# Audio-tower layer on one core: expert slots found by one-hot matmuls in one column group instead of four, and the q write moved behind the broadcast of the inverse sums

## The chip, the cores and the metric

The kernel runs on one NeuronCore of a Trainium2 chip. The metric is the device time of one launch in microseconds (us). TensorE (PE) is granted one of two clock levels, 1.2 or 2.4 GHz; the profile writes them as 0.5 and 1.0.

## The reference, cut to what matters

One layer in float32 over 32 clips of 188 tokens (T = 6016), 256 wide:

```python
h = conv_and_layernorm(x)                    # two frames to one token
h = h + attention(layernorm(h))              # 16 heads, scores times a decay, softmax, W_o
scores = softmax(layernorm(h) @ gate.T).T    # 16 experts x 6016 tokens
topk_weight, topk_idx = top_k(scores, 752)   # each expert takes its 752 best tokens
h = h + scatter_add(expert(xg[topk_idx]) * topk_weight) + shared(layernorm(h))
```

The change touches two places: the traffic of the attention stage, and the step that turns each expert's selection into a list of 752 token numbers.

## The kernel before, in words

The kernel has these stages, one after the other, with all engines meeting between them: convolution and layer norm; attention over 32 clips ("batches"); gate scores and token table; the shared feed-forward network with the threshold search beside it; the selection; the 16 experts.

**Attention.** Every engine runs the same sequence of bodies `batch(b, par)` for b = -3 to 33, unrolled at both ends and a loop of two bodies between. SyncE (SP) is only a DMA queue here; its body is `spread_halves`. q and k of a batch are computed on TensorE in halves (a high and a low float16 part) in the layout of the projection, written to DRAM (`q_halves`, `k_halves`) and read back in the layouts the score matmuls want. One body of SP issues, in this order: six reads of q for batch b+2 (`QD`, after `q_out` says that this batch's q has landed in DRAM), six reads of k (`KX`, after `k_out`), six reads of q for b+1 (`QX`), one write of the inverse softmax sums of b-1 (`inverse_sums`), six reads of k (`KD`), **one write of q of b+3** (after `ql_ready`, line 448, issued at L422), **four reads that spread the inverse sums over the heads** (`RD`, after `rs_out`, L456), and one write of k of b+3 (after `kl_ready`). `ql_ready` and `kl_ready` come from GpSimd (L530), which computes the low parts. GpSimd's `divide` (L552) multiplies the head outputs by `RD`; the product goes through L556 and L530 to the output projection on TensorE (L1360). The scores of batch b+2 begin on TensorE (L1257) in the sixth of the eight head steps of body b and wait there for `s_in`; the turned scores (L1282) wait for `st_in` at the start of body b+1.

**Selection.** For each expert the kernel has the rank of every chosen token. A rank is split into a = rank // 32 (24 values) and b = rank % 32. Tokens lie as 94 partitions by 64 columns. For four experts at a time (a "quarter", q = 0 to 3), VectorE (DVE) writes one-hot tables: `BO` (32 tables of b, L1148), `AO` (24 tables of a, L1150) and those times the token number (L1153); ScalarE (ACT, L644) scales the other half by the partition number. TensorE then multiplies, for each expert and each of 64 columns, a stationary operand of 94 rows by 32 columns (`BO`) with a moving operand of 48 columns (`AO`), and the 64 products accumulate in PSUM (L1485). Both operands are strided by 512 bytes. Experts of one quarter write to PSUM partitions 0, 32, 64 and 96, that is, they use the four 32-column groups of the array in turn. `BO` and `AO` have two buffers: DVE's quarter q waits for TensorE's quarter q-2 (`hot_used`). At the end DVE joins the two halves of the token number (L1158, L1159) and copies them into `IDX` (L1164, sixteen copies), all engines meet, and GpSimd gathers the first expert's tokens.

Of the kernel before, what the change touches and what calls it, by code (L numbers as in the profile page):

```python
# [17 lines left out]
ALU = mybir.AluOpType  # L18
# [4 lines left out]
HT = S // 2  # L23
# [3 lines left out]
E, CAP = 16, 2 * T // 16  # L27
# [9 lines left out]
NJ = CH // HT  # L37
SLOT_A, SLOT_B = 24, 32
SLOT_TILES = 6
# [55 lines left out]
def build(nc, x_t, conv_w, conv_b, gamma, beta, wq, wk_t, wv_t, wo, w_down, w_up_k, w_up_v, gate, s_g, s_u, s_d,  # L95
# [3 lines left out]
    q_dram, k_dram = (nc.dram_tensor(f"{n}_halves", (B, 2, 2, 128, S), F16) for n in ("q", "k"))  # L99
# [3 lines left out]
    with ctx:  # L103
        def sb(name, shape, dt=F32):
            return ctx.enter_context(nc.sbuf_tensor(name, shape, dt))

        def sem(name):
            return ctx.enter_context(nc.semaphore(name))

        PSUM = ctx.enter_context(nc.psum_tensor("psum", [128, 8 * 512], F32))  # L110
        bank = [PSUM[:, 512 * i:512 * (i + 1)] for i in range(8)]
# [51 lines left out]
        QS, KS2 = at2(4 * S, F16), at2(4 * S, F16)  # L163
# [34 lines left out]
        at5 = Place()  # L198
        QE = 4
# [3 lines left out]
        at5 = Place(search_end)  # L203
# [1 line left out]
        CGT, CEQ, NEED, LASTC, OFF = at5(1), at5(1), at5(1), at5(1), at5(1)  # L205
        SLI, SAI = at5(8 * 128, I32), at5(8 * 128, I32)
        A16, B16, TH16 = (at5(8 * 128, F16) for _ in range(3))
        I32T, ILOW = (at5(E // QE * SLOT_A) for _ in range(2))

        HW = H[:, :, :].rearrange("p t n -> p (t n)")  # L210
        AO = [HW[:, i * 24 * QC:(i + 1) * 24 * QC].bitcast(F16) for i in range(2)]
# [1 line left out]
        IDX = sb("slot_tokens", [128, E, SLOT_TILES], I32)  # L213
# [35 lines left out]
        def split3(hi_a, lo_a, hi_b, lo_b):  # L249
# [11 lines left out]
        q_done, qf_ready, ql_ready, k_done, kf_ready, kl_ready = (  # L261
            sem(n) for n in ("q_done", "qf_ready", "ql_ready", "k_done", "kf_ready", "kl_ready"))
# [3 lines left out]
        q_out, k_out, o_out, od_in, sums_in, rs_out, rd_in = (  # L266
            sem(n) for n in ("q_out", "k_out", "o_out", "od_in", "sums_in", "rs_out", "rd_in"))
# [8 lines left out]
        def valid(b):  # L276

            return not isinstance(b, int) or 0 <= b < B

        def at_least(eng, sem_, count):  # L280

            if not isinstance(count, int) or count > 0:
                eng.wait_ge(sem_, count)
# [5 lines left out]
        def batches(eng, body):  # L289

            for b in range(-3, 2):
                body(b, b % 2)
            with nc.Fori(1, B // 2 - 2, engines=bass.OrderedEngineSet([eng.engine]), head_slot={eng.engine: 0}) as i:
                body(2 * i, 0)
                body(2 * i + 1, 1)
            for b in range(B - 4, B + 2):
                body(b, b % 2)
# [66 lines left out]
        def hold(eng):  # L364

            eng.sem_inc(passed, 1)

        @block.sync
        def _(sp):
# [38 lines left out]
            def read(blocks, dense, dram, c, lows, par, landed):  # L408
                for h2 in range(2):
                    for r in range(3):  # L410
                        p = h2 * KR + r * HD
                        if blocks is not None:
                            dst = blocks[par][p:p + HD, :].rearrange("p (a n) -> p a n", n=CW)[:, :, h2 * HS:h2 * HS + S]
                        else:
                            dst = dense[par][p:p + HD, :].rearrange("p (a n) -> p a n", n=S)
                        sp.dma_start(dst, rows(dram, c, h2, lows[r])).then_inc(landed[par], 16)  # L416

            def write(dram, c, halves, low_ready, landed):
                if valid(c):
                    sp.wait_ge(low_ready, c + 1)  # L420
                    hold(sp)
                    sp.dma_start(dram[c, :, :, :, :].rearrange("l c p n -> p (l c) n"), halves.rearrange("p (m n) -> p m n", m=4)).then_inc(landed, 16)  # L422

            def spread_halves(b, par):
                c = b + 2
                if valid(c):
                    if isinstance(c, int) and c < 2:
                        sp.wait_ge(blanks_in, 16 * 9)
                    sp.wait_ge(q_out, 16 * c + 16)
                    hold(sp)  # L430
                    at_least(sp, s_done, HP * (c - 1))
                    hold(sp)
                    read(QD, None, q_dram, c, (0, 1, 0), par, s_in)
                    sp.wait_ge(k_out, 16 * c + 16)
                    hold(sp)
                    read(None, KX, k_dram, c, (0, 0, 1), par, s_in)
                if valid(b + 1):
                    at_least(sp, st_done, HP * b)
                    hold(sp)
                    read(None, QX, q_dram, b + 1, (0, 1, 0), 1 - par, st_in)  # L440
                c = b - 1
                if valid(c):
                    sp.wait_ge(sums_inverse, c + 1)
                    hold(sp)
                    sp.dma_start(r_dram[:, :].rearrange("h (q n) -> (h q) n", q=4), RS[0:64, :]).then_inc(rs_out, 16)
                if valid(b + 1):
                    read(KD, None, k_dram, b + 1, (0, 0, 1), 1 - par, st_in)
                write(q_dram, b + 3, QS, ql_ready, q_out)
                if valid(c):
                    sp.wait_ge(rs_out, 16 * c + 16)  # L450
                    hold(sp)
                    at_least(sp, on_ready, c)
                    hold(sp)
                    heads = r_dram[:, :].rearrange("(j g) n -> g j n", g=4)
                    for g in range(4):
                        sp.dma_start(RD[64 * (g % 2):64 * (g % 2) + 64, g // 2 * S:(g // 2 + 1) * S],  # L456
                                     heads[g].unsqueeze(1).broadcast_to((4, HD, S))).then_inc(rd_in, 16)
                write(k_dram, b + 3, KS2, kl_ready, k_out)
            batches(sp, spread_halves)
            meet(sp)  # L460

# [377 lines left out]
        def _(dve):  # L839
# [265 lines left out]
            step = Chain(dve, slots)  # L1105
# [35 lines left out]
            for q in range(E // QE):  # L1141
# [3 lines left out]
                bo = BO[par][0:HT, :].rearrange("p (b j w) -> p b j w", b=SLOT_B, j=NJ)  # L1145
                ao = AO[par][0:HT, :].rearrange("p (h a j w) -> p h a j w", h=2, a=SLOT_A, j=NJ)
                for b_ in range(SLOT_B):
                    last = nc.vector.tensor_scalar(bo[:, b_], quarter(B16, q), float(b_), None, ALU.is_equal)  # L1148
                for a_ in range(SLOT_A):
                    last = nc.vector.tensor_scalar(ao[:, 1, a_], quarter(A16, q), float(a_), None, ALU.is_equal)  # L1150
# [2 lines left out]
                nc.vector.tensor_tensor(ao[:, 0], ao[:, 1], quarter(TH16, q).unsqueeze(1).broadcast_to((HT, SLOT_A, NJ, 8 * QE)),  # L1153
                                        ALU.mult).then_inc(hot_ready, 1)
            dve.wait_ge(idx_done, 2)
            found = bank[0][:, 0:E // QE * 2 * SLOT_A].rearrange("p (q h a) -> p q h a", h=2, a=SLOT_A)
            low_ = ILOW.rearrange("p (q a) -> p q a", a=SLOT_A)
            step.link(nc.vector.tensor_copy(low_, found[:, :, 1]))  # L1158
            step.link(nc.vector.scalar_tensor_tensor(I32T.rearrange("p (q a) -> p q a", a=SLOT_A), found[:, :, 0], float(HT), low_, ALU.mult, ALU.add))  # L1159
            for ei in range(QE):  # L1160
                src = I32T[32 * ei:32 * ei + SLOT_B, :].rearrange("p (q m i) -> p q m i", m=SLOT_TILES, i=4)
                for i in range(4):
                    dst = IDX[32 * i:32 * i + 32, :, :].rearrange("p (q k) m -> p q k m", k=QE)[:, :, ei]
                    step.mark(nc.vector.tensor_copy(dst, src[:, :, :, i]))  # L1164
            meet(dve)

            dve.sem_inc(xgl_ready, 2)
# [47 lines left out]
        def _(pe):  # L1215
            mm = nc.tensor.matmul
            pe.wait_ge(summed, 1)
            for c in range(2):
                last = mm(bank[0][0:DL, 0:256], WDN[:, c * DL:(c + 1) * DL], WKT[:, c * 256:(c + 1) * 256], start=c == 0, stop=c == 1)
            last.then_inc(m1_done, 1)  # L1220
            pe.wait_ge(m1_copied, 1)
            for i, w_ in enumerate((WUK, WUV)):
                for c in range(2):
                    last = mm(bank[2 + i][:, c * 256:(c + 1) * 256], M1[0:DL, c * 128:(c + 1) * 128], w_[0:DL, :], start=True, stop=True)
# [4 lines left out]
            with pe.Fori(0, B // 4) as i:  # L1229
                for par in range(2):  # L1230
                    for j in range(2):
                        pe.wait_ge(xl_ready, 4 * i + 2 * par + j + 1)
                        xh, xl = XH[2 * par + j], XL[2 * par + j]
                        for qt in range(2):
# [4 lines left out]
                            n = 0  # L1239
                            for c in range(4):  # L1240
                                w = slice(W_CONV + c * D, W_CONV + (c + 1) * D)
                                x = slice(c * S + qt * HT, c * S + (qt + 1) * HT)
                                for a, w_ in split3(xh[:, x], xl[:, x], WH[:, w], WL[:, w]):
                                    last = mm(to, a, w_, start=False, stop=n == 11)
# [227 lines left out]
            for j in range(NJ):  # L1472
                last = nc.tensor.transpose(bank[4 + j // 4][0:HT, (j % 4) * 128:(j % 4 + 1) * 128], RANK[:, j * HT:(j + 1) * HT], ident)
            last.then_inc(slot_t_done, 1)

            for q in range(E // QE):
                par = q % 2
                pe.wait_ge(hot_row, q + 1)
                bo = BO[par][0:HT, :].rearrange("p (b w) -> p b w", b=SLOT_B)
                ao = AO[par][0:HT, :].rearrange("p (ha w) -> p ha w", ha=2 * SLOT_A)  # L1480
                for j in range(NJ):
                    for c in range(8):
                        for ei in range(QE):
                            col = j * 8 * QE + ei * 8 + c
                            last = mm(bank[0][32 * ei:32 * ei + 32, q * 2 * SLOT_A:(q + 1) * 2 * SLOT_A], bo[:, :, col], ao[:, :, col],  # L1485
                                      start=j + c == 0, stop=j + c == NJ + 6)
                last.then_inc(hot_used, 1)
            pe.drain().then_inc(idx_done, 2)
            meet(pe)
# [118 lines left out]
```

## Time and profile before

| | |
|---|---|
| time, three runs | 2143.69, 2147.39, 2147.61 us (median 2147.39) |
| profiled execution | 2143.69 us, its span 2141.9 us |
| TensorE busy | 1763.1 us, 82% of the span |
| VectorE, ScalarE, GpSimd busy | 1230.0, 908.1, 943.2 us |
| mean granted TensorE clock | 0.913 |
| attention, about 155 to 766 us | clock 0.97, DMA share 0.54 |
| selection, about 1189 to 1269 us | TensorE busy 26.4 of 80 us, clock 0.51 |

The span is from the first to the last instruction; 1.8 us of the profiled execution's own time lie outside it. An instruction group is named by engine and line, such as PE L1485. SPq is SyncE's DMA queue. Matmul durations include the latency through the array, so a stream of matmuls is paced by the distance between starts and not by the duration of one.

### The profile page before, as it was taken

How to read it: one execution, taken by the hardware profiler on the slowest of the kernel's cores; microseconds unless marked ns; L12 is line 12 of the kernel's file. 1: busy time of each engine (PE TensorE's matmuls, PEld its weight loads, DVE VectorE, ACT ScalarE, POOL GpSimd, SP SyncE). 2: the span in 40 equal slices, each digit the busy share in tenths (PEclk: the TensorE clock that was granted, in tenths of full speed). 3: DMA queues.
4: the chain of work that ended last, by engine and by line, in shares of the span. 5: the costliest groups of instructions: out<-in, count | busy, mean ns of one | idle time of the engine just before them, and what ended most of it. 6: DMA issues, size and time to landing. Idle time of an engine off the chain costs nothing.

```text
span 2141.9 us, 48763 instructions
## 1 busy us (share of the span) xinstructions
PE 1763.1 (82%) x15898; PEld 1280.2 (60%) x15898; DVE 1230.0 (57%) x3696; ACT 908.1 (42%) x1862; POOL 943.2 (44%) x921
## 2 busy tenths in 40 slices
PE   6957899999999845439999238999999999999997
PEld 5844566666666524327777235666666666666665
DVE  3875788888888843315555664444444444444442
ACT  3534556666666531113332144444444444444442
POOL 3851344444444320002222014666666666666666
PEclk9987999999999975559999558999999999999999
DMA  5614555555555511110000023333333333333312
GB/s 167 205 33 88 119 127 131 126 129 129 129 127 129 115 51 39 46 45 22 29 29 29 15 82 131 88 90 89 88 88 88 88 88 88 88 88 88 88 27 29
DMA packets 211857, 186.32 MB, mean 87 GB/s; under 512 B 157136, under 2 KB 192464, under 8 KB 205648
## 3 DMA queue, kind: packets, MB, share of 16 engines
q1 hardware_dynamic: 184912, 141.12, 24.8%
q0 software_dynamic: 26880, 44.36, 9.6%
q8 instruction: 38, 0.62, 0.1%
q14 instruction: 27, 0.22, 0.0%
HBM read 134.51 MB, written 50.44 MB: 86 GB/s over the span
## 4 chain that ended last, share of the span: by engine, by line
issue 33%; PE 20%; POOL 18%; DMA 12%; DVE 10%; SPq 3%; ACT 1%; POOLq 1%; DVEq 1%; PEld 0%; ACTq 0%; PEldq 0%
POOL arena L573 7%; DMA score_table<-arena 4%; DMA out<-hidden,arena 4%; POOL arena L599 4%; PE psum L1520 3%; POOL out L608 3%; DVE arena L981 3%; DVE psum L989 2%; PE psum L1360 2%; PE psum L1303 2%; PE psum L1257 2%; SPq L416 2%; PE psum L1325 2%; PE psum L1271 2%; PE psum L1537 1%
## 5 line engine op out<-in xcount | busy, mean ns | idle before, releaser
L573 POOL TENSOR_TENSOR arena<-arena 128x376 f16<-128x376 f32 x320 | 348.5, 1179 | 580.2 <-ACT arena L644 563.9
L1520 PE MATMUL psum<-arena,hidden 128*128 128x376 f16 x3072 | 503.2, 323 | 42.4 <-DVE arena L1192 41.5
L1520 PEld LDWEIGHTS psum<-arena,hidden 128*128 128x128 f16 x3072 | 296.5, 98 | 244.9 <-DVE arena L1192 62.8
L644 ACT ACTIVATE arena<-arena 128x376 f16<-128x376 f32 (+5 forms) x610 | 287.5, 474 | 59.4 <-DVE arena L1192 53.6
L1192 DVE SCALAR_TENSOR_TENSOR arena<-psum,arena 128x376 f32<-128x376 f32 x256 | 140.1, 547 | 281.3 <-ACT arena L821 186.9
L821 ACT ACTIVATE arena<-psum 128x376 f32<-128x376 f32 x256 | 123.7, 483 | 401.4 <-PE psum L1520 395.6
L981 DVE CUSTOM_DVE_ANT_0 arena<-psum,constants 128x188 f32<-128x188 f32 x768 | 227.9, 345 | 108.4 <-PE psum L1257 107.3
L644 ACT ACTIVATE arena<-psum 128x188 f32<-128x188 f32 (+8 forms) x467 | 173.8, 400 | 259.8 <-PE psum L1409 46.4
L1537 PE MATMUL psum<-hidden,arena 128*128 128x256 f16 (+1 forms) x2304 | 256.7, 273 | 15.3 <-POOL arena L573 15.3
L1537 PEld LDWEIGHTS psum<-hidden,arena 128*128 128x128 f16 (+1 forms) x2304 | 229.0, 103 | 39.8 <-POOL arena L573 18.4
L693 ACT ACTIVATE arena<-psum 128x564 f32<-128x564 f32 x256 | 164.0, 641 | 103.8 <-PE psum L1271 102.2
L608 POOL DMA_INDIRECT out<-hidden,arena x96 | 188.0, 1958 | 31.8 <-issue 20.8
L989 DVE TENSOR_TENSOR psum<-psum,constants 128x564 f32<-128x564 f32 x256 | 191.1, 746 | 6.9 <-PE psum L1282 6.9
L1174 DVE SCALAR_TENSOR_TENSOR hidden<-arena,hidden 128x1024 f16<-128x1024 f32 x96 | 186.9, 1949 | 6.7 <-ACT hidden L644 6.6
L530 POOL TENSOR_TENSOR arena<-arena 128x376 f16<-128x376 f32 x128 | 115.4, 901 | 169.4 <-ACT arena L644 163.9
L1446 PE MATMUL psum<-arena,weights_hi 128*128 (+1 forms) x512 | 128.6, 326 | 24.0 <-DVEq L1052 24.0
L1202 DVE TENSOR_SCALAR hidden<-psum,arena 128x256 f32<-128x256 f32 x96 | 45.0, 481 | 150.1 <-PE psum L1537 150.0
L1303 PE MATMUL psum<-arena 128*32 128x188 f32 (+1 forms) x2048 | 125.2, 332 | 4.6 <-ACT arena L693 0.8
L1257 PE MATMUL psum<-arena 96*128 96x188 f16 x768 | 108.0, 250 | 24.9 <-DVE arena L981 14.4
L1271 PE MATMUL psum<-arena 128*128 128x188 f16 x768 | 105.8, 246 | 25.9 <-DVE psum L989 20.1
L599 POOL DMA_INDIRECT arena<-token_table,arena x96 | 108.9, 1135 | 29.3 <-issue 14.0
L644 ACT ACTIVATE hidden<-arena 128x1024 f16<-128x1024 f32 x96 | 100.2, 1046 | 15.9 <-DMA arena<-e_g 14.8
(153 smaller groups left out, 2798.6 us busy)
## 6 DMA issues: line engine op xcount, KB each, us to landing
arena<-q_halves SPq DMA_DIRECT2D x384, 47.0 KB, 2.5
arena<-k_halves SPq DMA_DIRECT2D x384, 47.0 KB, 2.2
arena<-e_g SPq DMA_DIRECT2D x16, 1024.0 KB, 5.0
arena<-e_u SPq DMA_DIRECT2D x16, 1024.0 KB, 5.4
arena<-e_d SPq DMA_DIRECT2D x16, 1024.0 KB, 5.1
arena<-x_t SPq DMA_DIRECT2D x32, 376.0 KB, 3.5
weighed<-arena POOLq DMA_DIRECT2D x32, 376.0 KB, 4.0
token_table<-arena SPq DMA_DIRECT2D x8, 799.0 KB
```

The lines of the kernel that those rows point to most:

```text
L573: nc.gpsimd.tensor_tensor(dst, f, hi, ALU.subtract).then_inc(ready, 1)
L599: nc.gpsimd.indirect_dma_start(XG[par][0:n, m * ROW:(m + 1) * ROW], None, xtab[:, :], bass.IndirectOffsetOnAxis(ap=IDXG[par][0:n, m:m + 1] ...
L608: nc.gpsimd.indirect_dma_start(out[:, :], bass.IndirectOffsetOnAxis(ap=IDXS[par][0:n, m:m + 1], axis=0), EO[par][0:n, m * D:(m + 1) * D], ...
L644: return nc.scalar.activation(dst, src, ACT.Copy, scale=scale)
L693: nc.scalar.activation(PT[i % RING], TB[i % 2], ACT.Exp).then_inc(exp_done, 1)
L981: last = nc.vector.tensor_tensor_reduce(out=SC[t], in0=SB[t], in1=C[:, C_DECAY + t * S:C_DECAY + (t + 1) * S], scale=1.0, scalar=-3e38, op ...
L989: nc.vector.tensor_tensor(TB[j % 2], TB[j % 2], C[:, C_DECAY:C_DECAY + 3 * S], ALU.mult).then_inc(multiplied, 1)
L1174: nc.vector.scalar_tensor_tensor(WEL[par][:, c], WST[:, c], WSCALE, WEH[par][:, c], ALU.mult, ALU.subtract).then_inc(wl_ready[i], 1)
L1257: last = mm(SB[t], QD[cpar][0:2 * KR, i * CW + t * 128:i * CW + (t + 1) * 128], KX[cpar][0:2 * KR, i * S:(i + 1) * S], start=True, stop=True)
L1303: last = mm(OB[32 * k:32 * k + 32, :], V[cpar][p0:p0 + rows, v:v + 32], PT[a % RING][p0:p0 + rows, t * S:(t + 1) * S], start=n == 0, stop= ...
L1520: last = mm(bank[2 * (s % 2) + i][:, 0:CHUNK], w_, a, start=n == 0, stop=n == 5)
L1537: last = mm(bank[down_bank[m]][0:rows, 0:D], a, w_, start=n == 0, stop=n == 23)
```

## The change

Three edits. In `spread_halves` the write of q moves from before the four `RD` reads to behind them, right ahead of the write of k. In TensorE's selection loop the expert becomes the outer loop: each expert's 64 matmuls run one after another, and every expert writes to PSUM partitions 0 to 31, in columns of its own in bank 0 (experts 0 to 7) or bank 1 (8 to 15). On DVE the joining of the halves is done for each of the two banks on 32 partitions, and four copies of 32x96 elements take the place of sixteen of 32x24. The two scratch tiles grow to suit.

```diff
-        I32T, ILOW = (at5(E // QE * SLOT_A) for _ in range(2))
+        I32T, ILOW = at5(E * SLOT_A), at5(E * SLOT_A)
...
                 if valid(b + 1):
                     read(KD, None, k_dram, b + 1, (0, 0, 1), 1 - par, st_in)
-                write(q_dram, b + 3, QS, ql_ready, q_out)
                 if valid(c):
                     sp.wait_ge(rs_out, 16 * c + 16)
...
                                      heads[g].unsqueeze(1).broadcast_to((4, HD, S))).then_inc(rd_in, 16)
+                write(q_dram, b + 3, QS, ql_ready, q_out)
                 write(k_dram, b + 3, KS2, kl_ready, k_out)
...
-            found = bank[0][:, 0:E // QE * 2 * SLOT_A].rearrange("p (q h a) -> p q h a", h=2, a=SLOT_A)
-            low_ = ILOW.rearrange("p (q a) -> p q a", a=SLOT_A)
-            step.link(nc.vector.tensor_copy(low_, found[:, :, 1]))
-            step.link(nc.vector.scalar_tensor_tensor(I32T.rearrange("p (q a) -> p q a", a=SLOT_A), found[:, :, 0], float(HT), low_, ALU.mult, ALU.add))
-            for ei in range(QE):
-                src = I32T[32 * ei:32 * ei + SLOT_B, :].rearrange("p (q m i) -> p q m i", m=SLOT_TILES, i=4)
-                for i in range(4):
-                    dst = IDX[32 * i:32 * i + 32, :, :].rearrange("p (q k) m -> p q k m", k=QE)[:, :, ei]
-                    step.mark(nc.vector.tensor_copy(dst, src[:, :, :, i]))
+            for i in range(2):
+                src = bank[i][0:SLOT_B, 0:8 * 2 * SLOT_A].rearrange("p (e h a) -> p e h a", e=8, h=2)
+                low_ = ILOW[0:SLOT_B, i * 192:(i + 1) * 192].rearrange("p (e a) -> p e a", e=8)
+                step.link(nc.vector.tensor_copy(low_, src[:, :, 1]))
+                step.link(nc.vector.scalar_tensor_tensor(I32T[0:SLOT_B, i * 192:(i + 1) * 192].rearrange("p (e a) -> p e a", e=8), src[:, :, 0], float(HT), low_, ALU.mult, ALU.add))
+            for i in range(4):
+                src = I32T[0:SLOT_B, :].rearrange("p (e m i) -> p e m i", e=E, i=4)
+                step.mark(nc.vector.tensor_copy(IDX[32 * i:32 * i + 32, :, :], src[:, :, :, i]))
...
-                for j in range(NJ):
-                    for c in range(8):
-                        for ei in range(QE):
+                for ei in range(QE):
+                    e = QE * q + ei
+                    n = 0
+                    for j in range(NJ):
+                        for c in range(8):
                             col = j * 8 * QE + ei * 8 + c
-                            last = mm(bank[0][32 * ei:32 * ei + 32, q * 2 * SLOT_A:(q + 1) * 2 * SLOT_A], bo[:, :, col], ao[:, :, col],
-                                      start=j + c == 0, stop=j + c == NJ + 6)
+                            last = mm(bank[e // 8][0:SLOT_B, (e % 8) * 2 * SLOT_A:(e % 8 + 1) * 2 * SLOT_A],
+                                      bo[:, :, col], ao[:, :, col], start=n == 0, stop=n == 63)
+                            n += 1
                 last.then_inc(hot_used, 1)
```

## Rows read from the trace of the kernel before

**Rows 1.** Busy time in two stretches: the first and the fourth burst of the one-hot matmuls.
```profile
core 0: us, PE busy (x) PEld busy (x) DVE busy (x) ACT busy (x) POOL busy (x), PEclk, DMA share, GB/s
1229.40:1235.30 5.90, 5.74 (x256) 5.39 (x256) 5.41 (x17) 0.42 (x1) 0.00 (x0) 0.50 0.02 6
1262.80:1268.50 5.70, 5.61 (x256) 5.39 (x256) 0.00 (x0) 0.03 (x1) 0.00 (x0) 0.59 0.02 6
```

**Rows 2.** Timeline of SP's queue over two attention bodies: start, duration, line, transfer, count.
```profile
491.99 2.69 SPq L416 DMA_DIRECT2D arena<-k_halves  x6
...
501.99 0.43 SPq L422 DMA_DIRECT2D q_halves<-arena  x1
502.71 2.24 SPq L456 DMA_DIRECT2D arena<-inverse_sums  x4
505.68 0.41 SPq L422 DMA_DIRECT2D k_halves<-arena  x1
506.50 2.87 SPq L416 DMA_DIRECT2D arena<-q_halves  x6
...
523.74 0.41 SPq L422 DMA_DIRECT2D k_halves<-arena  x1
525.08 0.36 SPq L416 DMA_DIRECT2D arena<-q_halves  x1
```

**Rows 3.** The same timeline: the first and the last of 24 writes of q.
```profile
283.68 0.42 SPq L422 DMA_DIRECT2D q_halves<-arena  x1
...
701.14 0.42 SPq L422 DMA_DIRECT2D q_halves<-arena  x1
```

**Rows 4.** SP's waits from 280 to 720 us: total us, times, longest.
```profile
SPq L366 <- POOL arena L530: 26.4, 31, 1.4
```

**Rows 5.** DMA issues from 280 to 720 us: count, KB each, median us to landing.
```profile
arena<-k_halves SPq DMA_DIRECT2D x294, 47.0 KB, 2.2
...
q_halves<-arena SPq DMA_DIRECT2D x24, 188.0 KB, 3.4
...
k_halves<-arena SPq DMA_DIRECT2D x24, 188.0 KB, 3.4
```

**Rows 6.** TensorE's timeline at the first scores of the batch read in rows 2.
```profile
497.79 0.26 PE L1257 MATMUL psum<-arena 96*128 96x188 f16 x1
```

**Rows 7.** Selection, TensorE's timeline: the first and the fourth burst.
```profile
1229.42 5.86 PE L1485 MATMUL psum<-hidden,arena 94*32 94x48 f16 x256 [21.31 <-ACT hidden L644]
...
1262.89 5.63 PE L1485 MATMUL psum<-hidden,arena 94*32 94x48 f16 x256 [4.67 <-ACT hidden L644]
```

**Rows 8.** Selection, timelines of ScalarE and VectorE around the first quarters.
```profile
1223.95 5.42 ACT L644 ACTIVATE hidden<-hidden,constants 94x6144 f16<-94x6144 f16 x1 [47.67 <-DVE hidden L1153]
...
1223.78 4.41 DVE L1148 TENSOR_SCALAR arena<-arena 94x256 f16<-94x256 f16 x32
...
1235.33 4.42 DVE L1148 TENSOR_SCALAR arena<-arena 94x256 f16<-94x256 f16 x32 [0.49 <-PE psum L1485]
```

**Rows 9.** TensorE's timeline in short windows: the first four one-hot matmuls, then the first eight.
```profile
1229.42 0.29 PE L1485 MATMUL psum<-hidden,arena 94*32 94x48 f16 x4 [21.31 <-ACT hidden L644]
...
1229.42 0.37 PE L1485 MATMUL psum<-hidden,arena 94*32 94x48 f16 x8 [21.31 <-ACT hidden L644]
```

**Rows 10.** Attention, clock 1.0, two passes into one column group: the first, then both.
```profile
300.48 0.28 PE L1370 MATMUL psum<-constants,arena 128*8 128x128 f32 x1
...
300.48 0.39 PE L1370 MATMUL psum<-constants,arena 128*8 128x128 f32 x2
```

**Rows 11.** Gate scores, clock 0.5: two successive matmuls with 94 stationary columns.
```profile
930.82 0.23 PE L1397 MATMUL psum<-weights_hi,arena 128*94 128x16 f16 x1
930.90 0.23 PE L1397 MATMUL psum<-weights_lo,arena 128*94 128x16 f16 x1
```

**Rows 12.** VectorE's timeline at the end of the selection.
```profile
1268.61 0.26 DVE L1158 COPY arena<-psum 128x96 f32<-128x96 f32 x1 [11.23 <-PEq L1488]
...
1269.20 3.22 DVE L1164 CAST slot_tokens<-arena 32x24 int32<-32x24 f32 x16
```

## The prediction, made before the changed kernel was run

> **What bounds the kernel now.** I read the stages first (stretches of the span with TensorE's clock), then in attention the timeline of SP's queue, its waits and its landings, and in the selection the timelines of TensorE, ScalarE and VectorE.
>
> In attention TensorE is nearly always busy, and SP is nearly as full. One SP body issues 31 transfers. 24 q writes stand 417.46 us apart from first to last [rows 3], so a body takes 417.46/23 = 18.15 us. In the same 24 bodies SP waits 26.4 us for GpSimd's low parts [rows 4], 1.1 us a body; the rows show where: the four `RD` issues end at 504.95 and the k write starts only at 505.68 [rows 2]. The q write starts 0.35 us after what stands ahead of it and waits for nothing. So SP works 18.15 - 1.1 = 17.05 us a body, and its reserve is 1.1 us. The loads are not early either: the last k read of a batch is issued at about 494.3 and lands 2.2 us later [rows 2, 5], at 496.5; its first scores start at 497.79 [rows 6]. That slack is 1.3 us.
>
> In the selection nothing hides anything for long. A quarter costs VectorE 11.06 us (1223.78 to 1235.33 less the 0.49 of waiting), ScalarE then 5.42 us [rows 8], TensorE then 5.9 us [rows 7]. The sum of the two last, with the handing over, is about VectorE's time, so two buffers just suffice: VectorE waits for TensorE once, 0.49 us. All else in the kernel waits for this stage.
>
> **Part 1, the q write behind the `RD` reads.** Nothing is added or removed: 31 issues as before. The `RD` reads start 0.72 us earlier (502.71 - 501.99) [rows 2], and the inverse sums they need are in DRAM by then: that small write is issued ahead of six k reads, and six take 2.7 us [rows 2], longer than the 2.2 us in which a small transfer lands [rows 5]. The q write starts 2.5 us later, after the `RD` issues, just ahead of the k write. What is late next: the following body begins with the wait for this same q write to land (`q_out`), and that takes 3.4 us from its issue [rows 5]. Before, 506.50 - 501.99 = 4.5 us lay between, so the wait was free. Now only the q issue (0.43), some 0.15 of register work and the k write with the turn of the body lie between: 0.82 us in one body (505.68 to 506.50) and 1.34 in the other (523.74 to 525.08) [rows 2]. Unhindered, the q read would start 1.4 or 1.9 us after the q write; after a landing it starts at 3.4 + 0.25 = 3.65. The wait is 2.25 or 1.75, mean 2.0 us a body. Where SP still waits for `kl_ready`, q is landing meanwhile, so the new wait takes the place of the old 1.1 and isn't added to it.
>
> Behind the waiting instruction stand all reads of the next batches, `QD`, `KX`, `QX`, the sums and `KD`. TensorE's scores wait for them, and VectorE, ScalarE and GpSimd for TensorE. The wait depends only on SP's own write, so it can't shrink when the others get later. SP's body becomes 17.05 + 2.0 = 19.05 us against 18.15: +0.9 us for each of the 24 bodies between 280 and 720 us, less the 1.3 us slack once: 24 x 0.9 - 1.3 = **+20 us**. The bounds: the q write now follows the four `RD` reads into the same queue, so its landing may be longer; 4.0 us gives 1.5 x 24 - 1.3 = +35. With a landing of 3.0 us it is 0.5 x 24 - 1.3 = +11. If TensorE's loop swallows it whole, 0; and the `RD` reads 0.72 us earlier are worth at most 24 x 0.72 = -17. I take 3.4 because the k write, which follows the same `RD` reads closely today, lands in 3.4 us as well [rows 5].
>
> The Trainium skill ("DMA: Bandwidth & Descriptors", Anatomy of one DMA) says that most of a transfer's fixed 2 us is the receipt of the write, worst for HBM. By its fit 188 KB would land in 2.4 us, which would make the wait 1.0 us and this part nothing; the rows show 3.4 us, and the sum goes by them.
>
> **Part 2, one column group instead of four.** Count and shape stay: 4 x 256 matmuls, 32 stationary and 48 moving columns. Today four start together and the next four 0.08 us later (0.37 - 0.29) [rows 9], so one group has 83 ns per matmul and the stream 21 ns (5.86 us for 256). The clock is at its lower level, 1.2 GHz, where 48 columns take 40 ns and 32 columns of load 27 ns. Since four groups share each 83 ns, one group alone must lose; how much depends on whether a load hides behind the matmul ahead of it in the same group.
>
> The nearest row is the turn of the maxima: 8 stationary columns, moving 128, float32 in two passes, all in one 32-column group. The second pass starts 0.39 - 0.28 = 0.11 us after the first [rows 10]. At 2.4 GHz the stream alone is 2 x 128/2.4 = 107 ns, and with a load of 2 x 8 columns 113 ns. It speaks weakly for load plus stream. With 94 stationary columns the other picture stands: 80 ns between starts at 1.2 GHz [rows 11], which is 94/1.2 = 78, the load alone, the 13 ns of stream hidden. That is a matmul over the full width, not in a column group. I take the sum, (32 + 48)/1.2 = 67 ns, as the row of rows 10 is the one whose form is nearest. The bounds are 40 ns (all hidden) and 83 ns (today's group pace).
>
> Against this, the skill ("TensorE: Matmul & The Clock Gate", Back-to-back issue gap) gives N/1.2 for a cold array, 40 ns here; its section on packing small matmuls says that a load overlaps a running matmul only where the row groups differ, which would give the 67 ns. By the one the selection loses 9 us, by the other 30.
>
> A burst is then 255 x 67 + 260 ns for the last + about 0.3 us of standstill in a burst (5.86 us against 64 rounds of 83 ns and the last one's 0.26) = 17.6 us. That is more than half of VectorE's and ScalarE's time for two quarters, so TensorE never idles between bursts: quarter 0 runs 1229.42 to 1247.0, VectorE's quarter 2 waits for it and is ready for TensorE at 1263.6, before burst 1 ends at 1264.6; burst 2 ends at 1282, and quarter 3, begun by VectorE at 1264.6, is ready at 1281.1. So the end is 1229.42 + 4 x 17.6 = 1299.8 instead of 1262.89 + 5.63 = 1268.5 [rows 7]: **+31 us**. With 40 ns a burst is 10.8 us, VectorE and ScalarE rule again, and the end is at about 1278.5: +10. With 83 ns it is 4 x 21.8: +48.
>
> The clock: it stood at 0.50 in the first burst and rose only inside the fourth (0.59 mean) [rows 1]. The new bursts are longer and join up, but each matmul uses a quarter of the array's columns. If it rose after some 4.6 us, as in the fourth burst, a pair would cost 33 ns from there on, a burst 11.3 us, and the end come at +10. I leave it at the lower level, since three of four bursts of today's denser stream did.
>
> **Part 3, VectorE's copies.** Two instructions of 0.26 us on 96 elements become four on 192 (at most 0.52 each, by the fixed part about 0.36). Sixteen copies in 3.22 us, 0.20 each [rows 12], become four of 96 elements, 0.25 to 0.28. That is 3.8 us before and 4 x 0.4 + 4 x 0.28 = 2.7 after: **-1.1 us**, on the path, because all engines meet behind it (bounds -1.7 and 0).
>
> **Sum.** 2143.69 + 20 + 31 - 1.1 = 2193.6 against the profiled execution (span 2141.9 and 1.8 around it). That execution is the fastest of the three runs, 3.7 below their median; I place the forecast between, at **2196 us**.
>
> **Rivals.**
> - Selection cheap, attention as forecast: loads hidden in the group, or the clock rises. Rows 11 speak for it, rows 10 and 1 against. 2143.7 + 20 + 10 - 1 = 2173; 2176 by the median.
> - Attention absorbs the move, selection as forecast: q lands sooner than 3.4 us with nothing behind it, or TensorE's loop has slack that I don't see. Against it stand 1.1 us of reserve and 1.3 us of slack. +0 to +8, so 2174 to 2182.
> - Both cheap: 2150 to 2160.
> - Dearer: 83 ns a matmul, or a q landing of 4 us behind `RD`: 2210 to 2216.
> - Faster: the chain through GpSimd's multiply by `RD` sets the attention loop, and each body gains the 0.72 us. That is -17 at most, 2127. It decides only if the selection loses less than that, so below about 50 ns a matmul with hidden loads. Against it: SP's new wait lies in the same loop, and it is longer than the 0.72 us.
>
> **How the numbers follow.** This kernel's measurement can tell about 0.2%, 4 us, from no change. Forecast 0.42; selection cheap 0.20; attention absorbed 0.18; dearer 0.08; both cheap 0.07; faster 0.03; none to be seen 0.02. The range 2165 to 2214 leaves out both cheap, the two last, and the ends. Slower is 0.95, same 0.02, faster 0.03.
>
> **What would show it.** Body of SP about 19 us; the q read right after a wait of about 2 us, none left for `kl_ready`; TensorE waiting for the k and q reads once a body. Starts of L1485 67 ns apart, bursts of 17.6 us joined up, VectorE waiting some 12 us ahead of quarter 2; four casts at L1164's place. Wrong: starts 40 ns apart, a clock of 1.0 within the bursts, or SP bodies of 18.2 us.

## The result: 3.7% slower, and the profile after

| | before | changed |
|---|---|---|
| median | 2145.67 us (4 runs, 2143.69 to 2147.61) | 2225.35 us (4 runs, 2219.07 to 2228.68) |
| ratio | | 1.0368, 95% interval 1.0342 to 1.0394 |
| span of the profiled execution | 2141.9 us | 2224.9 us |

The forecast was 2196 us with a range of 2165 to 2214. The direction and both places were right; both terms were too small, and the measured time lies above the range. One of the four executions of attn_only, below, took 2267.02 us at a mean granted clock of 0.792, and it is left out of that comparison.

SP's timeline of the changed kernel over two bodies answers [rows 2]:

```profile
501.50 2.22 SPq L455 DMA_DIRECT2D arena<-inverse_sums  x4
504.07 0.42 SPq L422 DMA_DIRECT2D q_halves<-arena  x1
504.68 0.40 SPq L422 DMA_DIRECT2D k_halves<-arena  x1
508.76 2.84 SPq L416 DMA_DIRECT2D arena<-q_halves  x6
...
524.17 0.42 SPq L422 DMA_DIRECT2D q_halves<-arena  x1
524.78 0.41 SPq L422 DMA_DIRECT2D k_halves<-arena  x1
528.44 1.39 SPq L416 DMA_DIRECT2D arena<-q_halves  x3
```

After the k write nothing is issued for 3.7 us (505.08 to 508.76) and then for 3.25 us. The waits of the same queue say on what, against [rows 4]:

```profile
SPq L366 <- DMA q_halves<-arena: 58.5, 24, 3.3
SPq L366 <- POOL arena L530: 3.2, 5, 0.9
```

The wait for GpSimd, 26.4 us before, has nearly gone, and 2.4 us a body for q to land have come. TensorE now waits for the loads in every body (its waits from 280 to 760 us):

```profile
PE psum L1256 <- DMA arena<-k_halves: 34.9, 25, 2.7
```

The landings, against [rows 5]: q takes longer than before, and k too.

```profile
q_halves<-arena SPq DMA_DIRECT2D x25, 188.0 KB, 4.0
k_halves<-arena SPq DMA_DIRECT2D x24, 188.0 KB, 3.7
```

The q writes answer to [rows 3]; there are 23 bodies between these two:

```profile
288.58 0.41 SPq L422 DMA_DIRECT2D q_halves<-arena  x1
...
739.39 0.42 SPq L422 DMA_DIRECT2D q_halves<-arena  x1
```

(739.39 - 288.58)/23 = 19.60 us a body, against 18.15. SP's 17.05 us of work and its measured waits, (58.5 + 3.2)/24 = 2.6 us, give the same.

In the selection TensorE's timeline has one row for all four bursts, where before there were four with gaps between ([rows 7] shows the first and the fourth). The stretch below it (the columns are those of [rows 1]) gives the clock:

```profile
1267.40 85.53 PE L1486 MATMUL psum<-hidden,arena 94*32 94x48 f16 x1024 [21.31 <-ACT hidden L644]
```

```profile
1267.40:1353.00 85.60, 85.53 (x1024) 85.33 (x1024) 27.43 (x130) 16.27 (x3) 0.00 (x0) 0.50 0.01 2
```

(85.53 - 0.26)/1023 = 83.4 ns from start to start, at the lower clock from first to last. The stage begins its first burst 1267.40 - 1229.42 = 38.0 us later than before. That is nearly all attention's loss, though not to the microsecond: in sel_only below, whose attention is that of before, the first burst starts at 1231.95, 2.5 us later. The last matmul ends at 1352.93 instead of 1268.52, 84.4 us later: the selection adds 46.4. VectorE waits and then joins the halves; these rows answer to [rows 8] and [rows 12]:

```profile
1288.97 4.42 DVE L1148 TENSOR_SCALAR arena<-arena 94x256 f16<-94x256 f16 x32 [16.16 <-PE psum L1486]
...
1353.02 0.35 DVE L1159 COPY arena<-psum 32x192 f32<-32x192 f32 x1 [31.66 <-PEq L1490]
...
1354.54 1.03 DVE L1163 CAST slot_tokens<-arena 32x96 int32<-32x96 f32 x4
```

From the first copy (at 1353.02) to the end of the last cast it takes 2.55 us, against 3.81 before: -1.3. The sum, 38.0 + 46.4 - 1.3 = 83.1 us, is the difference of the spans, 83.0.

### The profile page after: what moved, and what is told of

Same layout as the page of the kernel before. It is cut to its first block, busy times and chain, and to the rows that moved or that the text cites. A ratio compares the mean times of both kernels' runs of the same rounds, so it can differ in the third digit from the quotient of the medians.

```text
span 2224.9 us, 48753 instructions
## 1 busy us (share of the span) xinstructions
PE 1832.0 (82%) x15898; PEld 1347.1 (61%) x15898; DVE 1226.0 (55%) x3686; ACT 909.1 (41%) x1862; POOL 946.0 (43%) x921
## 4 chain that ended last, share of the span: by engine, by line
issue 32%; SPq 17%; POOL 16%; DMA 15%; PE 10%; DVE 4%; PEld 4%; ACT 1%; POOLq 1%; DVEq 0%; PEldq 0%; ACTq 0%
SPq L416 13%; POOL arena L573 6%; DMA q_halves<-arena 4%; DMA score_table<-arena 4%; DMA out<-hidden,arena 4%; POOL arena L599 4%; PEld psum L1486 4%; PE psum L1522 3%; POOL out L608 3%; SPq L455 3%; PE psum L1539 1%; POOL hidden L508 1%; POOL arena L513 1%; DVE arena L981 1%; PE psum L1396 1%
## 5 line engine op out<-in xcount | busy, mean ns | idle before, releaser
L644 ACT ACTIVATE arena<-psum 128x188 f32<-128x188 f32 (+8 forms) x467 | 174.1, 400 | 267.9 <-PE psum L1408 46.4
L1256 PEld LDWEIGHTS psum<-arena 96*128 96x128 f16 x768 | 57.8, 99 | 105.4 <-issue 55.7
```

The source lines that it names most:

```text
L644: return nc.scalar.activation(dst, src, ACT.Copy, scale=scale)
L1256: last = mm(SB[t], QD[cpar][0:2 * KR, i * CW + t * 128:i * CW + (t + 1) * 128], KX[cpar][0:2 * KR, i * S:(i + 1) * S], start=True, stop=True)
```

## The experiments

### Each part alone

attn_only is the kernel before with only the move of the q write. sel_only is the kernel before with only TensorE's loop, DVE's copies and the two scratch tiles.

**attn_only.** 

> Only the move of the q write, the selection as before. Theory (SP's body is its work plus the wait for q to land, and it paces the stage): SP bodies of 19.6 us as in the changed kernel, no wait for GpSimd left, +36 to +39 us against before. Rival (the two parts act on each other, for example through the clock): clearly more or less than that, under +30 or over +45 us.

Measured: ratio 1.0166 (1.0145 to 1.0186), 2180.95 us against 2144.21, +37. SP waits 51.5 us for q in 22 bodies; its landing, from 280 to 720 us:

```profile
q_halves<-arena SPq DMA_DIRECT2D x23, 188.0 KB, 3.8
```

**sel_only.** 

> Only the selection edits, the order of SP's queue as before. Theory (83 ns for each matmul in one column group): 1024 starts 83 ns apart, TensorE's end of the selection 46 us later than before, the copies 1.4 us shorter, +43 to +46 us in all. Rival (the slow pace comes only with the changed attention stage): less than +35 us.

Measured: 1.0206 (1.0189 to 1.0223), 2189.43 us, +45. The burst of 1024 matmuls takes 85.53 us here too. 37 + 45 = 82 against 80 for both: within the noise of these runs (the interval of the first alone is some 4 us either way) the parts add up.

### What makes q late: distance, and what stands around it

```diff
-                write(q_dram, b + 3, QS, ql_ready, q_out)
...
                     for g in range(4):
+                        if g == 2:
+                            write(q_dram, b + 3, QS, ql_ready, q_out)
                         sp.dma_start(RD[...], ...)
```

**q_after_two_broadcasts.** 

> Selection as before; the q write stands behind two of the four broadcast reads instead of four, 1.1 us earlier in SP's queue. Theory (only the distance between the q write and the next q read counts, landing about 3.9 us): the wait shrinks by 1.1 us a body, bodies of 18.5 us, +8 to +16 us against before. Rival (a q write behind any broadcast read lands late, whatever the distance): bodies of 19 us and more, over +25 us.

Measured: 0.9994 (0.9984 to 1.0004), no difference from before. Both expectations were too high. SP's waits from 280 to 720 us:

```profile
SPq L366 <- POOL arena L533: 18.3, 24, 1.4
SPq L366 <- DMA q_halves<-arena: 6.2, 13, 0.8
```

Its q lands in 3.2 us, 0.6 to 0.8 sooner than with all four reads ahead. So issuing q 1.1 us earlier took away more than 1.1 us of wait, and what is left, 0.5 us in every second body, takes the place of a part of the wait for GpSimd. On the worth of an early broadcast this run says nothing: two of the four reads come earlier, but GpSimd's `divide` waits for all four (`rd_in`), and it waits as long as before (49.0 us against 49.2 from 280 to 720 us).

**gap_between_writes** puts two 4 KB reads between the q and the k write of attn_only.

```diff
                 write(q_dram, b + 3, QS, ql_ready, q_out)
+                at_least(sp, spare_in, 32 * (b + 3))
+                hold(sp)
+                for i in range(2):
+                    sp.dma_start(SPARE[16 * i:16 * i + 16, :], blank[16 * i:16 * i + 16, 0:128]).then_inc(spare_in, 16)
                 write(k_dram, b + 3, KS2, kl_ready, k_out)
```

> The q write behind all four broadcast reads as in the change, selection as before, and two small reads between the q and the k write, so that k follows 1.5 us behind q instead of 0.6. If it is the k write close behind that makes q land in 3.8 us instead of 3.4, q lands in 3.2 to 3.4 here. If it is the broadcast reads ahead of it, 3.8 stays. The bodies in either case 19 to 19.9 us.

Measured: one run, 2169.38 us against 2148.8 of before on that chip, +21 where attn_only lost 37, although SP issues more. SP's waits:

```profile
SPq L368 <- DMA q_halves<-arena: 22.3, 23, 2.1
```

and the landing:

```profile
q_halves<-arena SPq DMA_DIRECT2D x23, 188.0 KB, 3.2
```

A part of SP's timeline gives the distance of the two writes:

```profile
498.61 0.43 SPq L424 DMA_DIRECT2D q_halves<-arena  x1
499.24 0.81 SPq L463 DMA_DIRECT2D spare<-blank  x2
500.22 0.41 SPq L424 DMA_DIRECT2D k_halves<-arena  x1
```

All four broadcast reads are still ahead of q, and q lands in 3.2 us. So it was the k write, 188 KB started 0.6 us behind, that made it 3.8 to 4.0. With 1.6 us between the two writes it lands as early as where the order is that of before (3.4 us in [rows 5], 3.2 in sel_only, 3.5 at most). This is one execution, but q_after_two_broadcasts agrees: there k follows 2.1 us behind q, and q lands in 3.2 us as well.

### How much reserve SP has

The comment in the code below is not in the kernels.

```diff
                 write(k_dram, b + 3, KS2, kl_ready, k_out)
+                at_least(sp, spare_in, 32 * (b + 3))
+                hold(sp)
+                for i in range(2):       # 4 in four_idle_issues, with 64 * (b + 3) above
+                    sp.dma_start(SPARE[16 * i:16 * i + 16, :], blank[16 * i:16 * i + 16, 0:128]).then_inc(spare_in, 16)
```

**two_idle_issues.** 

> The kernel before with two added 4 KB reads into a spare tile at the end of every SP body, about 0.9 us of issuing. Theory (SP has 1.1 us of reserve a body and loses nothing before it is used up): within 4 us of before. Rival (each added issue delays the loads and so the scores at once): +0.9 us for 24 to 30 bodies, +20 us or more.

Measured: 1.0069 (1.0046 to 1.0092), +14 us. **four_idle_issues.** 

> The same with four added reads, about 1.8 us a body. Theory: 0.7 us a body beyond the reserve, bodies near 18.9 us, +12 to +20 us. Rival (SP does not pace the stage, the loss of the change comes from the late broadcast or from traffic): less than +5 us.

Measured: 1.0149 (1.013 to 1.0168), +32 us. SP's waits for GpSimd were 26.4 us in [rows 4]; in these two kernels, in this order:

```profile
SPq L368 <- POOL arena L536: 16.3, 22, 1.4
```

```profile
SPq L368 <- POOL arena L536: 4.7, 10, 1.4
```

Neither expectation held. With four added issues SP's queue does set the pace: hardly any other wait is left. But the reserve of 1.1 us can't be used up before it costs. By SP's timelines two added issues take 1.0 us of its time and four 2.0. The first 1.0 us took only 10 us out of the waits and cost 14; the second cost 18. TensorE's waits show the lateness at once. First two_idle_issues, where before there was no such wait in the same 440 us, then four_idle_issues, where the output projection's wait for GpSimd was 1.6 us before:

```profile
PE psum L1263 <- DMA arena<-k_halves: 9.0, 14, 1.2
```

```profile
PE psum L1366 <- POOL arena L536: 17.1, 21, 2.5
```

The second has the late broadcast in its path: GpSimd's wait for `RD` is 70.8 us there, against 49.2 before. That a late TensorE then makes `kl_ready` late too, and so keeps SP's wait alive, fits this and is not shown by itself.

**sums_from_scalar** turns it round and takes five issues away from SP.

```diff
-                    sp.dma_start(r_dram[:, :].rearrange("h (q n) -> (h q) n", q=4), RS[0:64, :]).then_inc(rs_out, 16)
...
-                    for g in range(4):
-                        sp.dma_start(RD[...], ...)
...
+                    if j == 4:
+                        sums_out(b - 1)
+                    elif j == 6:
+                        sums_spread(b - 1)
```

`sums_out` holds the same write and `sums_spread` the same four reads, issued by ScalarE.

> The kernel before with the write of the inverse sums and the four broadcast reads issued from ScalarE's queue (after its head steps 4 and 6) instead of SP's: SP's body falls by about 3.1 us to 14 us. If SP's issuing costs time even while SP still has reserve, as the two added issues said, the stage gets shorter: -5 to -20 us. If TensorE and VectorE alone set 18.1 us a body, or the 2.6 us of issuing a body hurts ScalarE, no change or up to +15 us.

Measured: 1.0043 (1.003 to 1.0055), +7 us. SP's waits:

```profile
SPq L366 <- POOL arena L516: 112.8, 28, 4.8
```

With SP at leisure nothing is gained. GpSimd's wait for `RD` falls from 49.2 to 12.5 us, so this is also the run that tells of an early broadcast: it brought nothing here. What holds the body at about 18 us now wasn't isolated; GpSimd waits longer for ScalarE (125.0 us against 96.5 at the low parts), which fits a small price of ScalarE's issuing. None of the kernels run is faster than before beyond the noise.

### What a pair of load and matmul costs in one column group

Nine streams of 128 matmuls stand behind the last burst of the kernel before, in bank 3, which nothing reads.

```diff
+                    if kind == "plain":
+                        mm(X[0:32, 0:48], bo3[:, :, n], ao3[:, :, n], start=f, stop=l)
+                    elif kind == "moving_dense":
+                        mm(X[0:32, 0:48], bo3[:, :, n], af[:, 48 * n:48 * n + 48], start=f, stop=l)
...
+                    elif kind == "both_dense":
+                        mm(X[0:32, 0:48], bf[:, 32 * n:32 * n + 32], af[:, 48 * n:48 * n + 48], start=f, stop=l)
```

**streams_cold.** 

> The kernel before with nine extra streams of 128 matmuls behind the last burst, into a PSUM bank that nothing reads: one column group as in the change; the same with a dense moving operand, a dense stationary one, both dense; 24 moving columns; 16 stationary columns; two column groups in turn; 96 dense moving columns; full width of 128 stationary columns. Starts apart, if the strided reads set the pace (80 elements at about 1 ns): 83, less with either dense, 40 to 67 with both dense, 58 with 24 moving, 67 with 16 stationary, 42 for two groups. If load and stream add up with a fixed part (27 + 40 + 17 ns): 83 for all four of the first, 63 with 24 moving, 70 with 16 stationary, 42 for two groups, 123 with 96 moving, and full width faster, 40 to 60. If it is a floor for any pair in one group: 83 everywhere but 96 moving, two groups 42.

TensorE's timeline; a stream's pace, the time from one start to the next, is (its duration - 0.26)/127:

```profile
1266.00 10.85 PE L1497 MATMUL psum<-hidden,arena 94*32 94x48 f16 x128
1276.67 7.43 PE L1499 MATMUL psum<-hidden,arena 94*32 94x48 f16 x128
1283.93 10.83 PE L1501 MATMUL psum<-hidden,arena 94*32 94x48 f16 x128
1294.58 5.30 PE L1503 MATMUL psum<-hidden,arena 94*32 94x48 f16 x128
1299.70 7.40 PE L1505 MATMUL psum<-hidden,arena 94*32 94x24 f16 x128
1306.95 10.66 PE L1507 MATMUL psum<-hidden,arena 94*16 94x48 f16 x126
...
1317.54 6.19 PE L1509 MATMUL psum<-hidden,arena 94*32 94x48 f16 x126
1323.56 10.42 PE L1511 MATMUL psum<-hidden,arena 94*32 94x96 f16 x128
1333.91 5.30 PE L1513 MATMUL psum<-hidden,arena 94*128 94x48 f16 x128
```

As in the change: 83 ns (L1497). Only the moving operand dense: 57 (L1499). Only the stationary one dense: 83 (L1501). Both dense: **40 ns** (L1503), which is 48/1.2, so the load hides wholly behind the matmul ahead of it, in the same column group. 24 strided moving columns: 57 again (L1505); 96 dense ones: 80 (L1511). 16 stationary columns change nothing: 83 (L1507). Full width is no faster than one group (L1513). So in all these streams but the one with two groups the pace is the largest of three: the array's stream, the moving read and the load's read. A strided moving read takes 83.4/48 = 1.74 ns a column, a strided load 57/32 = 1.77. Nothing is added up. Two groups in turn (L1509) come to (6.19 - 0.26)/125 = 47 ns, where half of 83 would be 42; why they lose the rest wasn't tried.

**streams_warm.** 

> The nine streams again, each behind 24 dense matmuls of 512 columns that bring the clock to 1.0. If strided reads have a pace of their own, strided streams stay at 83 and 57 ns while the both-dense one falls from 40 to 20 to 27 and 96 dense columns from 80 to 40. If the strided pace follows the array's clock, 83 becomes 42.

For eight of the nine streams this failed as a test of the clock: behind 24 matmuls of 512 columns it was still 0.50. Their paces were as above, but for two groups in turn, 55 ns. The first 24, right behind the four-group burst, did bring it to 1.0, and the plain stream, with the strided operands of the change, began there and ended at 0.50. A window between two later streams, then two inside the plain one (columns as in [rows 1]):

```profile
1325.00:1335.40 10.40, 10.40 (x26) 3.48 (x24) 0.00 (x0) 0.00 (x0) 0.00 (x0) 0.50 0.00 0
```

```profile
1275.40:1276.90 1.50, 1.50 (x19) 1.49 (x19) 0.00 (x0) 0.00 (x0) 0.00 (x0) 1.00 0.00 0
1279.50:1286.00 6.50, 6.50 (x81) 6.50 (x79) 0.00 (x0) 0.00 (x0) 0.00 (x0) 0.50 0.01 3
```

TensorE's timeline has 18 plain matmuls in 1.69 us at the higher clock and 81 in 6.93 us at the lower: (1.69 - 0.26)/17 = 84 and (6.93 - 0.26)/80 = 83 ns. A higher clock would not have shortened the change's stream.

**moving_strides** gives the same answer for other strides, again by chance. Each of its streams is 64 matmuls with a dense stationary operand.

```diff
+            for n in range(64):
+                mm(X[0:32, 0:48], bf[:, 32 * n:32 * n + 32], af[:, 0:384].rearrange("p (a s) -> p a s", s=8)[:, :, n % 8], start=n == 0, stop=n == 63)
```

> Thirteen streams of 64 matmuls behind the last burst of the kernel before, dense stationary operand, 48 moving columns with a stride of 1, 2, 4, 8, 16, 32, 64, 128, 192, 240, 250, 254 and 256 elements of two bytes. If any stride slows the read, 40 ns at stride 1 and 83 from a small stride on, 250 and 254 too. If it is the alignment to a large power of two, only 256 (and perhaps 128) are slow and 240 to 254 run at 40.

Strides of 2, 4, 8 and 16 elements (4, 8, 16 and 32 bytes), and of 256:

```profile
1275.46 1.76 PE L1493 MATMUL psum<-hidden,arena 94*32 94x48 f16 x64
1277.06 3.06 PE L1495 MATMUL psum<-hidden,arena 94*32 94x48 f16 x64
1279.95 5.76 PE L1497 MATMUL psum<-hidden,arena 94*32 94x48 f16 x64
1285.53 5.87 PE L1499 MATMUL psum<-hidden,arena 94*32 94x48 f16 x64
...
1330.05 5.52 PE L1515 MATMUL psum<-hidden,arena 94*32 94x48 f16 x64
```

```profile
1275.50:1277.00 1.50, 1.50 (x67) 1.50 (x64) 0.00 (x0) 0.00 (x0) 0.00 (x0) 1.00 0.00 0
1277.10:1279.80 2.70, 2.70 (x66) 2.70 (x63) 0.00 (x0) 0.00 (x0) 0.00 (x0) 1.00 0.03 6
1280.00:1282.00 2.00, 2.00 (x27) 2.00 (x25) 0.00 (x0) 0.00 (x0) 0.00 (x0) 1.00 0.00 0
1282.50:1285.40 2.90, 2.90 (x36) 2.90 (x35) 0.00 (x0) 0.00 (x0) 0.00 (x0) 0.50 0.00 0
```

The paces are 25, 45, 87 and 89 ns, and 83 at the stride of the kernel. From 16 bytes on every stride costs the same within a few ns (83 to 94 over ten strides from 8 to 256), 250 and 254 elements too: it isn't the power of two. The windows (columns as in [rows 1]) show a clock that was 1.0 up to a point inside the stream with stride 8: that stream keeps its 87 ns at either level. At 1.0 a 4-byte stride runs at 25 ns and an 8-byte one at 45. The Trainium skill ("Advanced Engine Details and Errata", Memory Cachelines) describes this: SBUF is read in lines of 16 bytes, full speed wants two hits on a line, and a new line for each element costs. The runs agree from 16 bytes on. At the higher clock two hits, the 8-byte stride, are not yet full speed: 45 against 25 ns. At the lower clock that stride wasn't run.

### The cause inside the kernel itself

```diff
-                ao = AO[par][0:HT, :].rearrange("p (h a j w) -> p h a j w", h=2, a=SLOT_A, j=NJ)
+                ao = AO[par][0:HT, :].rearrange("p (h k j w u) -> p h k j w u", h=2, k=3, j=NJ, u=8)
...
-                    last = nc.vector.tensor_scalar(ao[:, 1, a_], quarter(A16, q), float(a_), None, ALU.is_equal)
+                    last = nc.vector.tensor_scalar(ao[:, 1, a_ // 8, :, :, a_ % 8], quarter(A16, q), float(a_), None, ALU.is_equal)
...
-                ao = AO[par][0:HT, :].rearrange("p (ha w) -> p ha w", ha=2 * SLOT_A)
+                ao = AO[par][0:HT, :].rearrange("p (k w u) -> p k w u", k=6, u=8)
...
-                                      bo[:, :, col], ao[:, :, col], start=n == 0, stop=n == 63)
+                                      bo[:, :, col], ao[:, :, col, :], start=n == 0, stop=n == 63)
```

**moving_in_lines.** 

> The selection of the changed kernel with SP's order as before, and AO laid out so that eight of a matmul's 48 moving elements lie together (16 bytes), the next eight 4096 bytes on; BO stays strided by 512 bytes; results unchanged. VectorE's writes into AO become strided and dearer. If the strided moving read is what makes 83 ns, the starts fall to 57 ns, the pace of the strided load, a burst to 14.6 us, and the whole is +10 to +30 us over before instead of +45, with VectorE's longer quarters in it. If the pace comes from the single column group, the starts stay 83 ns apart and the time at +45 us or more.

Measured: 1.0307 (1.029 to 1.0325), +66 us where +10 to +30 was expected, so worse than sel_only. TensorE (the second burst; all four have this duration) and VectorE:

```profile
1267.92 14.78 PE L1487 MATMUL psum<-hidden,arena 94*32 94x48 f16 x256 [10.39 <-ACT hidden L644]
```

```profile
1216.70 13.75 DVE L1150 TENSOR_SCALAR hidden<-arena 94x256 f16<-94x256 f16 x24
1230.49 6.69 DVE L1154 TENSOR_TENSOR hidden<-hidden,arena 94x2048 f16<-94x2048 f16 x3
```

The matmuls of the real selection, in one column group and with the real data, go at (14.78 - 0.26)/255 = 57 ns once their moving operand lies in 16-byte pieces. That half of the cause is shown in place. The price went to VectorE: its 24 strided writes take 13.75 us instead of 3.3, a quarter 25 us instead of 11, and it became the bound. I misjudged that by far.

## Why the prediction was wrong, by its steps

- **The new wait, its place and who is behind it**: right. SP waits for q in every body, the wait for GpSimd nearly goes (3.2 us of 26.4), TensorE waits for the loads.
- **The landing, 3.4 us**: this is the term of part 1 that was mis-sized. Measured 4.0 (attn_only 3.8). I looked at what would be ahead of the q write and not at what would be close behind it; gap_between_writes shows the k write to be the cause. I had 2.0 us of wait and a body of 19.05; it was 2.4 us and 19.6. The prediction set beside the sum a landing of 2.4 us, by the fit of the Trainium skill ("DMA: Bandwidth & Descriptors", Anatomy of one DMA). That section is on transfers issued by GpSimd; SP's writes of q took 3.2 to 4.0 us (medians) in all runs here.
- **The count of bodies and the slack**: I multiplied by 24 and took off 1.3 us. From the eighth q write to the last (288.58 to 758.94 us, before 283.68 to 720.52) 24 bodies lost 33.5 us, and 4.9 us had been lost by the eighth. Of these some are chance: that write came anywhere from 281.4 to 284.6 us in kernels whose attention is unchanged. The slack of 1.3 us gave nothing back that can be seen, and the idle issues fit that: lateness costs before the slack is used up.
- **The broadcast 0.72 us earlier**, the rival for faster: it brought nothing. In the change GpSimd waits as long for `RD` as before (50.4 us in 22 bodies against 49.2 in 24), and in sums_from_scalar, where it waits 12.5 us, the time is 7 us longer.
- **67 ns a matmul**: this is the term of part 2 that failed, and in its mechanism. Load and stream in one group don't add up; both_dense at 40 ns shows the load hidden, as [rows 11] had hinted. My row for adding [rows 10] had float32 in two passes and 8 columns, a weak likeness, and 0.11 us didn't tell 107 from 113. What made 83 ns is the strided moving read. The number stood in [rows 9]: four groups each took 83 ns over a matmul. I took that for four groups sharing something and kept it as a bound; it was each group's own time, four at once. The dearer rival (83 ns, a q landing of 4 us, 2210 to 2216) named both causes of what came, as alternatives, with a chance of 0.08 in all; with both they make 35 + 48 - 1 = 82 us more.
- **The two rules of the Trainium skill** ("TensorE: Matmul & The Clock Gate"). The one in Packing small matmuls is that a load overlaps running matmuls only where row groups differ. both_dense contradicts it for this shape: 40 ns with every pair in the same rows and columns. The one in Back-to-back issue gap, N/1.2 for a cold array, agrees with the dense streams (40 ns for 48 columns, 80 for 96) and not with the strided one (83 for 48).
- **The clock stays at its lower level**: right, over 85.6 us. As the plain stream keeps 83 ns at either level, the rival in which a higher clock makes a pair cheaper could not have come true with these operands.
- **VectorE's copies, -1.1 us**: right (-1.3).
- **The time**: 80 us more instead of 50, and the range ended at 69 because it held the bound of either part, and not those of both.

## What to carry to other kernels

When several groups run side by side, the time from one start to the next within a group is the price of doing without the others, until a row shows that they share something. Look at the access pattern of each operand before reckoning in columns per clock. And for a write that is soon waited for, ask what is issued right behind it as well as ahead of it; if the ends of two terms have different causes, let the range hold both at once.

## What the runs showed that I had not expected

- Four column groups read strided operands at the same time: 21 ns a matmul in [rows 7], 47 in two groups, 83 in one. Column groups here hide the cost of the stride, not only fill the array.
- TensorE streamed for 85.6 us without a pause at a granted clock of 0.50. Of nine times 24 matmuls of 512 columns on the same one-hot operands eight left it there as well, 10.4 us each; the first, behind four groups at 21 ns a matmul, rose to 1.0 and took 6.1 us. What held it down wasn't tried.
- Two more issues on a queue that waited 1.1 us a body cost 14 us while waits of 16.3 us were left, and five issues fewer, with the waits up from 26.4 to 112.8 us, gained nothing.
